# Deferring the last low passes of a row and reordering the copies of queued units in an attention kernel with a dense mask

## What was changed

A unit is `late` when it is the last pair of its row, its successor is the diagonal unit, and the unit after that is a turned one: units 1, 4, 8, 13 and 19. For these, TensorE runs `low_X` not in step g+2 but in step g+3, behind the next cosines and the first two transposes; VectorE's `add_X` moves accordingly into the middle of that step. For queued units ScalarE makes the second half of `DH` (`high_D`) at the end of their own step and no longer between the halves of the next unit's exponentials, and GpSimd subtracts the second straight half (`DL`) ahead of the second queued half (`XSL`). Entries of BIAS, MEAN and CENTRE move by one or two steps.

```diff
             t.g, t.a, t.k = g, a, k
+            t.late = False
...
+        for last, diagonal, first in zip(units, units[1:], units[2:]):
+            last.late = last.pair and not diagonal.pair and first.turned and first.split
...
-            if p3 is not None and p3.pair:
+            if p3 is not None and p3.pair and not p3.late:
                 p3.addX = adds
                 last_add[p3.k] = adds
                 adds += 1
...
+            if p3 is not None and p3.late:
+                p3.addX = adds
+                last_add[p3.k] = adds
+                adds += 1
...
-        BIAS = [7, 10, 11, 14, 15, 18, 21, 22]
-        MEAN = [9, 11, 13, 15, 17, 20, 22, 24]
-        CENTRE = [10, 14, 15, 18, 21, 22, 25, 25]
+        BIAS = [7, 9, 10, 14, 15, 18, 21, 23]
+        MEAN = [9, 12, 14, 15, 18, 20, 23, 25]
+        CENTRE = [10, 14, 15, 18, 20, 21, 25, 27]
...
                     part = slice(2 * h, 2 * h + 2)
-                    if t.queued and h == 1:
-                        low_queued(t, 1)
                     if h == 0 or not t.highA:
...
                     nc.gpsimd.tensor_tensor(DL[t.d % 2][:, part, :], M[slot(t.tileD)][:, part, :],
                                             DH[t.d % 2][:, part, :], ALU.subtract).then_inc(s_LD, 1)
+                    if t.queued and h == 1:
+                        low_queued(t, 1)
...
                         exponentials(t, h)
-                    if h == 0 and p1 is not None and p1.queued:
-                        high_D(p1)
                     if g in FINISH and h == 0:
...
                     if t.queued and h == 1:
                         high_queued(t, 1)
+                        high_D(t)
...
-                if p3 is not None and p3.pair and g < UNITS:
+                if p3 is not None and p3.pair and not p3.late and g < UNITS:
                     add_X(p3)
...
                         masked_X(t, 1)
+                    if p3 is not None and p3.late and h == 1:
+                        add_X(p3)
                     if p1 is not None and p1.turned:
                         low_X(p1, h)
...
                 if p1 is not None and p1.turned and g not in FINISH:
                     turned(p1, 0)
                     turned(p1, 1)
+                if p3 is not None and p3.late:
+                    low_X(p3)
                 soon = p1 is not None and (p1.queued or g == UNITS - 1) and p2 is not None and p2.pair
...
-                if p2 is not None and p2.pair and not soon:
+                if p2 is not None and p2.pair and not soon and not p2.late:
                     low_X(p2)
```

More of the change, by code:

```diff
@@ L1076, in _ @@
             for g in range(UNITS):
-                t, p1, p2 = unit(g), unit(g - 1), unit(g - 2)
+                t, p1, p2, p3 = unit(g), unit(g - 1), unit(g - 2), unit(g - 3)
                 if g:
```

## The computation

```python
def _L0_gnn_ref(x, A_shape, W, bias, b):
    y = jnp.linalg.norm(x, axis=-1, keepdims=True)
    A = x @ x.T / (y @ y.T)
    A = A * b
    A = jnp.tanh(A / 8.0) * 8.0
    A = jnp.exp(A) * A_shape
    A = A / jnp.sum(A, axis=-1, keepdims=True)
    x = A @ x
    return x @ W.T + bias
x = _layernorm(x + _L0_gnn_ref(x, adj, L0_gnn_W, L0_gnn_bias, L0_gnn_b), axis=-1)
```

## Where the time went without the edit

| what | value |
|---|---|
| median of the runs | 337.62 us |
| the profiled execution's own time | 336.96 us |
| its span in the trace | 335.2 us |
| PE busy | 319.0 us (95%) |
| POOL (GpSimd) busy | 278.4 us (83%) |
| ACT (ScalarE) busy | 255.5 us (76%) |
| DVE (VectorE) busy | 246.1 us (73%) |
| one half of DL or of XSL on POOL | 2.13 us |
| one half of DH on POOL | 1.04 us |
| granted TensorE clock | 0.998 |

### Its profile

One profiled execution on the slowest core, in us unless ns is written; L12 is line 12 of the kernel. 1 busy time (PEld: TensorE's weight loads), 2 busy tenths in 40 slices (PEclk: granted clock), 3 DMA queues, 4 the chain that ended last, 5 costly groups with the idle time before them and its releaser, 6 DMA issues.

```text
span 335.2 us, 4809 instructions
## 1 busy us (share of the span) xinstructions
PE 319.0 (95%) x1646; PEld 170.0 (51%) x1646; DVE 246.1 (73%) x363; ACT 255.5 (76%) x428; POOL 278.4 (83%) x200
## 2 busy tenths in 40 slices
PE   6899999999999999999999999989999999999994
PEld 5555544555455445544555554444545455464564
DVE  4999985679567685579777477686868678687776
ACT  6877696678867979678968759776869669788595
POOL 2551369978999999999999999999998969879745
PEclk9999999999999999999999999999999999999999
DMA  6999946976696499968499888869999997924006
GB/s 190 409 414 416 419 205 123 380 282 252 117 383 252 79 303 320 306 281 330 108 305 331 225 364 290 208 269 248 397 205 372 248 363 234 305 38 87 2 2 250
DMA packets 63480, 86.43 MB, mean 258 GB/s; under 512 B 51552, under 2 KB 52320, under 8 KB 55264
## 3 DMA queue, kind: packets, MB, share of 16 engines
q1 hardware_dynamic: 63312, 86.06, 79.1%
q10 hardware_dynamic: 144, 0.07, 0.1%
HBM read 71.43 MB, written 2.10 MB: 219 GB/s over the span
## 4 chain that ended last, share of the span: by engine, by line
PE 61%; ACT 11%; POOL 10%; DVE 7%; issue 4%; DMA 3%; SPq 2%; DVEq 0%
PE S L946 17%; PE accX L1022 6%; PE accX L1021 6%; PE accX L1032 6%; PE accD L1003 6%; PE accD L995 6%; PE accD L997 5%; PE TZ L968 5%; POOL DL L429 4%; ACT S L523 4%; POOL XSL L410 3%; DMA M<-in_adj 3%; DVE M L787 3%; ACT S L525 2%; ACT XH L532 2%
## 5 line engine op out<-in xcount | busy, mean ns | idle before, releaser
L429 POOL TENSOR_TENSOR DL<-M,DH 128x1024 f16<-128x1024 f32 x64 | 136.5, 2132 | 5.9 <-ACT DH L547 2.7
L523 ACT ACTIVATE S<-S,scale 128x1024 f32<-128x1024 f32 x72 | 78.4, 1089 | 52.5 <-PE S L946 51.7
L778 DVE SCALAR_TENSOR_TENSOR M<-S,M 128x1024 f32<-128x1024 f32 x56 | 68.4, 1221 | 51.0 <-ACT S L525 50.9
L787 DVE SCALAR_TENSOR_TENSOR M<-S,M 128x1024 f32<-128x1024 f32 x72 | 87.6, 1216 | 15.9 <-ACT S L525 15.1
L525 ACT ACTIVATE S<-S 128x1024 f32<-128x1024 f32 x72 | 72.6, 1008 | 2.3
L422 POOL CAST DH<-M 128x1024 f16<-128x1024 f32 x52 | 53.9, 1037 | 16.7 <-DVE M L787 16.6
L946 PE MATMUL S<-xhi 128*128 128x512 f16 x140 | 53.2, 380 | 3.3 <-DVE M L787 3.1
L410 POOL TENSOR_TENSOR XSL<-M,XSH 128x1024 f16<-128x1024 f32 x24 | 51.3, 2136 | 5.2 <-ACT XSH L540 5.0
L946 PE MATMUL S<-xlo,xhi 128*128 128x512 f16 x140 | 53.1, 379 | 0.0
L946 PE MATMUL S<-xhi,xlo 128*128 128x512 f16 x140 | 53.1, 379 | 0.0
L995 PE MATMUL accD<-DH,vH 128*128 128x512 f16 x128 | 48.5, 379 | 1.4 <-POOL DH L422 1.4
(11 more groups left out here) (128 smaller groups left out, 353.7 us busy)
## 6 DMA issues: line engine op xcount, KB each, us to landing
M<-in_adj SPq DMA_DIRECT2D x64, 1024.0 KB, 7.6
xrow<-in_x SPq DMA_DIRECT2D x8, 256.0 KB, 7.9
xT<-in_xt SPq DMA_DIRECT2D x8, 256.0 KB, 8.4
out<-xrow SPq DMA_DIRECT2D x7, 256.0 KB, 2.1
XH<-XSH SPq DMA_TRANSPOSE x12, 4.8
XL<-XSL SPq DMA_TRANSPOSE x12, 4.4
out<-xrow SPq DMA_DIRECT2D x3, 64.0 KB, 1.9
wrow<-in_wt SPq DMA_DIRECT2D x1, 64.0 KB, 3.6
```

What stands on the lines that cost most here:

```text
L429: nc.gpsimd.tensor_tensor(DL[t.d % 2][:, part, :], M[slot(t.tileD)][:, part, :], DH[t.d % 2][:, part, :], ALU.subtract).then_inc(s_LD, 1)
L523: nc.scalar.activation(half, half, ACT.Tanh, scale=scale[:, :]).then_inc(s_tanh, 1)
L778: nc.vector.scalar_tensor_tensor(tile, S[:, part, :], PSCALE, tile, ALU.mult, ALU.mult) \
L787: nc.vector.scalar_tensor_tensor(tile, S[:, part, :], PSCALE, tile, ALU.mult, ALU.mult) \
```

## Forecast, written ahead of the run

TensorE was taken to set the pace, busy 319.0 of 335.2 us, leaving idle time to win. Gains of 1.2 + 0.9 + 0.7 + 0.5 = 3.3 us, less about 1.1, gave 2.2 net: 335.4 us, range 333.6 to 337.7.

## Measured

Change in run time: -1.5%.

The changed kernel takes 332.77 us (median of 4 runs, 331.8 to 333.4) against 337.65 us (4 runs, 337.38 to 337.72): a ratio of 0.9854, 95% interval 0.9825 to 0.9884.

The account below looks back on a forecast made before the run.

Parts of the forecast that it names:

- The late low passes only reorder TensorE's work; I give them nothing: On TensorE: running the late low passes later changes only the order of its work; worth nothing.
- the 7.7 us of named waits: TensorE's waits: 3.1 us VectorE's mask, 1.8 turned tile's low part, 1.4 GpSimd's high copy, 1.4 its low part.
- GpSimd's adds moved out of the steps of units 11 and 22: GpSimd's bias add and centring leave the 210 to 220 us stretch, about 1.2 us; unit 11's bias add, 0.9 us.
- The straight low half first, 0.5 us: On GpSimd, ahead of the second queued half: low part some 2 us sooner, worth 0.5 of 1.4 us waits.
- The second high copy in its own step, 0.7 us of the mask waits: ScalarE's 1.05 us copy leaves the exponentials' chain to the mask: some 0.7 us off 3.1 us of mask waits.
- Given back, 1.1 us: GpSimd nearly full around these stretches, moved work returning in steps 23 to 27: about 1.1 us taken off.
- the forecast of 2.2 us net: Whole kernel: 3.3 us of gains less about 1.1 us given back, 2.2 us net.
- The other side: New TensorE waits, diagonal unit's low part and queued transpose: about 4 us, 338.6 us; chance of slower by over 0.2%: 0.14.

## Looking back

### Why the prediction was wrong

**The main cause.** The kernel went from 337.65 to 332.77 us. More than half of it, 2.9 us, comes from where TensorE runs the last low passes of a row. With that part of the change alone the kernel took 334.83 us (ratio 0.9915). With the same passes deferred but put ahead of the next cosines it took 337.85 us (0.9994), no gain. The step of the prediction that failed is "The late low passes only reorder TensorE's work; I give them nothing". The work is the same, but TensorE was waiting in the step that it moved into. Two steps after a diagonal unit TensorE has no mirrored tile to sum, so little work lies between its cosines and its third transpose. That transpose needs a PSUM bank that VectorE frees with its first low part, and VectorE does this only behind the two masks of the new unit. So the wait ends when the chain of cosines, tanh, exp, two masks and low part is through. In the step of unit 11 the cosines start at 101.43 us and the first low part is done at about 108.1 us, 6.7 us later; TensorE's own work up to there is 6.05 us. Four passes of 0.216 us, 0.86 us in all, now fill the hole: that step grew only from 7.76 to 7.85 us and the one before it fell from 9.10 to 8.24 us, 0.77 us won. With the late passes alone the five row ends gained 0.4 to 0.8 us each, 3.2 us together, and 0.4 us of it was given back behind unit 22, where TensorE waited longer for GpSimd. The waits of the transposes for VectorE's low part, 1.8 us before, are gone. The prediction named them among what could be won, and then gave them neither a term nor a reason to stay. It also called the 7.7 us of named waits most of TensorE's 16.2 us of idle time; they are a little less than half. The Trainium skill, "PSUM — Partial Sum Buffer", section "Engine vs sequencer instructions", says that matmuls start and complete in program order. The traces agree: the passes put ahead of the cosines of unit 11 at 101.27 us never moved into the wait of 0.45 us that ended at 108.80 us.

**GpSimd's adds moved out of the steps of units 11 and 22: right in the mechanism, too large at unit 11.** The forecast was 1.2 us for the bias add and the centring at unit 22 and 0.9 us for the bias add at unit 11. With BIAS, MEAN and CENTRE alone changed the kernel took 336.41 us (ratio 0.9953), 1.6 us less; with ScalarE's means left where they were, 336.51 us. So GpSimd's adds are what counts. At unit 22 they stood ahead of a high copy that TensorE waited 1.21 us for; without them the two steps behind unit 22 fell from 19.99 to 18.99 us. The two steps behind unit 11 fell only from 18.99 to 18.74 us. In both places the second step won more (1.65 and 0.64 us), but the first grew by 0.65 and 0.39 us, since the add moved to an earlier step delays GpSimd's straight low half, and TensorE waited longer for it.

**The straight low half first, 0.5 us: right only together with the lists.** The order of the copies alone (this half ahead of the second queued half, and the second high copy in its own step) gave 338.04 us, ratio 1.0000. It took away the 1.4 us of waits for GpSimd's low part, yet the next step gave the same amount back (0.30 us less, then 0.29 us more behind unit 22), because GpSimd's work ahead of the next high copy is as long as before. Once the lists have shortened that work the order pays: the lists alone leave a wait of 1.04 us for this low half, and order and lists together gave 335.00 us, 2.7 us below the kernel before against 1.6 us for the lists alone. The two-input subtraction that makes this matter takes 2.13 us for 1024 elements per partition, a copy 1.04 us. The Trainium skill, "GPSIMD Engine Reference", section 3.1, measures 4497 ns for a two-input fp32 add of 2048 elements. Half of that, 2.25 us, is an estimate from this page for 1024 elements; the subtraction in the trace, which has one fp16 input and an fp16 result, is 5% shorter.

**The second high copy in its own step, 0.7 us of the mask waits: not borne out.** Of the 3.1 us of mask waits 1.0 us lay in the start, which the copy does not touch. With order and lists together the mask waits behind units 4, 11 and 22 are still 0.31 us each. Behind units 11 and 22 they are shorter, 0.21 and 0.22 us, with the late passes alone, where the copy stays in its old place. Near the end, in two steps where the chain had run through this copy, the mask wait rose from 0.27 to 0.50 us and each step grew by 0.22 us. GpSimd's own waits for this copy, 2.7 us before, are gone, which may be part of what the order gives. The copy was not tried apart from the low half's order, so its share stays open.

**Given back, 1.1 us.** The prediction took this off for moved GpSimd work coming back in steps 23 to 27. With the lists alone about 1.0 us does come back, 0.65 us in step 23 and 0.39 us in step 12, but through an add moved to an earlier step and with nothing in steps 25 to 27. With the new order of the copies as well it does not come back: steps 12 and 23 take 8.26 us each, against 8.83 and 8.82 us before. Between the two parts of the change it is less: late passes alone gained 2.9 us and all the rest 2.7 us, 5.6 us together, and the whole change 4.9 us. The intervals are too wide to make much of 0.7 us. In the whole change TensorE comes to GpSimd's high copy behind unit 22 sooner and waits 0.98 us there, so the two steps take 18.88 us and not the 18.13 us of order and lists together. Over the whole middle, from unit 3 to unit 35, the two parts are nearly additive in the traces, 2.79 + 2.85 = 5.64 us against 5.55 us.

**What was luck.** For everything but the late passes the forecast of 2.2 us net lies near the 2.7 us measured. Its terms do not fit one by one: the 0.7 us for the high copy did not show in the mask waits, and the 1.1 us taken off was not lost once lists and order stood together. The two errors pull in opposite ways.

**The other side.** The prediction's strongest way to a slower kernel was new waits of TensorE at the diagonal unit's low part, and a queued low half that comes too late. Neither came. Taking the passes from in front of the diagonal unit's low part shortened that step by their full 0.86 us (9.10 to 8.24 us), and the changed kernel has no wait of TensorE for a DMA transpose.

### What to carry to other kernels

In this kernel, work of a nearly saturated engine that had its operands already was worth its time in a stretch where that engine waited on a loop of a fixed length through other engines: the same four passes gained 2.9 us inside the loop and nothing one place ahead of it. So list such stretches and count the work inside the loop. Where a helper engine was full, changing the order of its work only moved the wait to its next product (ratio 1.0000) until work was also taken out ahead of that product; so try such pairs together. A wait that the profile shows in a sum should get a term, or a reason why it stays.

### What the runs showed of the hardware that I had not expected

A wait of TensorE cost more than its idle time says. In the step of unit 11 the profile shows 0.45 us, and filling the hole gave 0.77 us. Two things hide the rest. A matmul of 512 columns is drawn 0.38 us long though the next can start 0.216 us after it, so that about 0.16 us of such a stop lies under the modelled end of the one before. And the wait for the second bank lies inside the merged record of eight transposes, 1.25 us long before and 1.04 us after. This helps to explain how 1.8 us of shown waits could be worth 2.9 us.
